# Third layer of a four-layer kernel: copies of the sums' bank and the output sum moved to the front of their pipeline step

**Trace summary.** One profiled execution on the slowest core, in us unless ns is written; L12 is line 12 of the kernel. 1 busy time (PEld: TensorE's weight loads), 2 busy tenths in 40 slices (PEclk: granted clock), 3 DMA queues, 4 the chain that ended last, 5 costly groups with the idle time before them and its releaser, 6 DMA issues. The chain is left out here.

```text
span 9845.8 us, 141494 instructions
## 1 busy us (share of the span) xinstructions
PE 8108.7 (82%) x35042; PEld 2751.7 (28%) x35042; DVE 7794.0 (79%) x9341; ACT 7518.2 (76%) x8315; POOL 6167.6 (63%) x3354
## 2 busy tenths in 40 slices
PE   5999999999999995306888888888888888882788
PEld 2333333333333331101222222222222222220233
DVE  6777777777777776866888888888888888884787
ACT  4766666666666664556999999999999999992887
POOL 3555555555555553006988988988888898892111
PEclk9999999999999998658999999999999999996899
DMA  2000000000000001253223223223223223325554
GB/s 85 13 12 11 11 13 11 12 11 11 13 11 12 11 9 77 89 181 95 59 62 69 60 62 70 62 60 69 64 58 69 67 58 65 68 58 136 133 138 120
DMA packets 258449, 565.42 MB, mean 57 GB/s; under 512 B 71659, under 2 KB 179787, under 8 KB 244183
## 3 DMA queue, kind: packets, MB, share of 16 engines
q1 hardware_dynamic: 221746, 536.51, 22.4%
q0 software_dynamic: 35744, 17.87, 1.0%
HBM read 367.15 MB, written 186.72 MB: 56 GB/s over the span
## 5 line engine op out<-in xcount | busy, mean ns | idle before, releaser
L1226 POOL TENSOR_TENSOR l_a<-l_a 128x1018 f32<-128x1018 f32 x2117 | 3919.3, 1883 | 520.7 <-ACT l_a L1389 520.7
L1351 DVE TENSOR_TENSOR l_r<-l_pps,l_a 128x509 f32<-128x509 f32 x4234 | 2655.2, 680 | 553.6 <-PE l_pps L1239 522.3
L1389 ACT ACTIVATE l_a<-l_a 128x2036 f32<-128x2036 f32 x1194 | 2269.2, 1901 | 22.4 <-ACT l_a L1382 22.2
L1382 ACT ACTIVATE l_a<-l_qps 128x1018 f32<-128x1018 f32 x1593 | 1606.6, 1018 | 403.3 <-PE l_qps L1239 397.3
L1239 PE MATMUL l_qps<-l_mv,wst 123*128 123x509 bf16 x4248 | 1292.3, 386 | 690.5 <-DMA l_mv<-pw 408.6
L599 POOL TENSOR_TENSOR a_pr<-a_pr 128x768 f32<-128x768 f32 x384 | 896.4, 2334 | 798.0 <-DVE a_pr L537 782.2
L1239 PE MATMUL l_pps<-l_mv,wst 123*128 123x509 bf16 x4234 | 1343.1, 384 | 27.1 <-DVE l_r L1351 19.2
L1292 PE MATMUL l_aux<-l_r,l_sums 128*32 128x509 f32 x8448 | 1159.0, 615 | 178.8 <-ACT l_cs L1412 118.4
L675 ACT ACTIVATE a_g<-a_fps 128x512 f32<-128x512 f32 x1152 | 645.4, 595 | 744.7 <-PE a_fps L419 624.2
L1357 DVE TENSOR_SCALAR l_a<-l_qps 128x1018 int32<-128x1018 int32 x796 | 961.3, 1208 | 9.6 <-PE l_qps L1239 8.0
L537 DVE TENSOR_TENSOR a_pr<-a_qkv,a_at 128x768 f32<-128x768 f32 x576 | 855.1, 1537 | 2.2
(11 more groups left out here) (180 smaller groups left out, 11912.3 us busy)
## 6 DMA issues: line engine op xcount, KB each, us to landing
l_mv<-pw SPq DMA_DIRECT2D x1608, 79.5 KB
l_gx<-g SPq DMA_DIRECT2D x66, 1040.0 KB
l_sh<-planes SPq DMA_DIRECT2D x536, 127.2 KB, 6.5
planes<-l_s SPq DMA_DIRECT2D x66, 1018.0 KB, 4.6
a_xt<-g SPq DMA_DIRECT2D x192, 160.0 KB, 3.3
pw<-pw_hi SPq DMA_DIRECT2D x20, 1000.0 KB
pw<-pw_mid SPq DMA_DIRECT2D x20, 1000.0 KB
pw<-pw_lo SPq DMA_DIRECT2D x20, 1000.0 KB
```

The costliest lines, as they stand in the source:

```text
L1226: g.tensor_tensor(a, a, a, ALU.mult).then_inc(sq_p, 1)
L1351: v.tensor_tensor(to, pps[:, (2 * m + h) % P_BANKS, 0:SUB], pair_of(A, m)[:, h, :], ALU.mult).then_inc(mul_done, 1)
L1382: s_.activation(pair_of(A, s), q, ACT.Abs).then_inc(abs_a, 1)
L1389: s_.activation(a, a, ACT.Abs_reciprocal_sqrt, bias=1.0).then_inc(root_done, GROUP)
```

**Timings so far.**

- time, median of 3: 9840.27 us (9829.57 to 9864.85)
- profiled execution, its own time: 9847.68 us
- profiled execution, span: 9845.8 us
- PE busy in the span: 8108.7 us (82%)
- DVE busy: 7794.0 us (79%)
- ACT busy: 7518.2 us (76%)
- POOL busy: 6167.6 us (63%)
- third layer, matmuls into `aux` start: 4524.4 to 8945.9 us

**Computes.**

```
wins = jnp.stack([xp[:, :, i:i + H, j:j + W] for i in range(K) for j in range(K)])
pw = wins[..., None] ** jnp.arange(DEG_P, dtype=x.dtype)
P = jnp.einsum('pbchwi,fcpi->fpbchw', pw, A)
Q = 1.0 + jnp.abs(jnp.einsum('pbchwi,fcpi->fpbchw', pw[..., 1:1 + DEG_Q], Bc))
out = jnp.sum(P / Q, axis=(1, 3))
```

**Modification.** The three operations that read `aux` outside the main chain go from the end of their step to its start, in the same step: on VectorE the sum of the output `add`, on ScalarE the copy of the sums (`S`) and the copy of the centre tap (`CS`). Their waits and arguments stay as they were, and the step numbers too. Nothing is added or taken away.

```diff
--- before.py
+++ after.py
@@ -1335,6 +1335,11 @@
                     v.tensor_tensor(O[:, k, :], aux[:, 0:SUB], CS[:, c, :], ALU.add).then_inc(o_added, 1)
 
                 def step(it, s):
+                    m = s - LAG_LATE
+                    sub, n = divmod(m, NPAIR2)
+                    u, j = divmod(sub, NSUB)
+                    if m >= 0 and n == CPAIR and j == 2:
+                        add(u % 2, (u + 1) % 3, it * BODY + u + 1, it * BODY + u + 2, (it * (BODY // 2) + u // 2) * (NSUB * 16))
                     m = s - LAG_MUL
                     if m >= 0:
                         sub, n = divmod(m, NPAIR2)
@@ -1356,13 +1361,6 @@
                         q = qps[:, 2 * (s % Q_PAIRS):2 * (s % Q_PAIRS) + 2, 0:SUB]
                         v.tensor_scalar(pair_of(A, s).bitcast(I32), q.bitcast(I32), 0x7FFFFFFF, None,
                                         ALU.bitwise_and).then_inc(abs_v, 1)
-                    m = s - LAG_LATE
-                    if m < 0:
-                        return
-                    sub, n = divmod(m, NPAIR2)
-                    u, j = divmod(sub, NSUB)
-                    if n == CPAIR and j == 2:
-                        add(u % 2, (u + 1) % 3, it * BODY + u + 1, it * BODY + u + 2, (it * (BODY // 2) + u // 2) * (NSUB * 16))
 
                 run_steps(dve, step)
                 add(0, (NSUP - 2) % 3, NSUP + 1, NSUP + 2, NSUP // 2 * (NSUB * 16))
@@ -1375,6 +1373,20 @@
                 act.wait_ge(cleared, 3)
 
                 def step(it, s):
+                    m = s - LAG_COPY
+                    sub, n = divmod(m, NPAIR2)
+                    u, j = divmod(sub, NSUB)
+                    if m >= 0 and n == 7:
+                        act.wait_ge(summed, it * (len(BURSTS) * SUBS) + len(BURSTS) * (sub + 2))
+                        if j == 0:
+                            act.wait_ge(s_stored, it * (BODY * 16) + 16 * (u + 2))
+                        s_.activation(S[:, u % 2, j * SUB:(j + 1) * SUB], aux[:, 0:SUB], ACT.Copy).then_inc(s_copied, 1)
+                    m = s - LAG_LATE
+                    sub, n = divmod(m, NPAIR2)
+                    u, j = divmod(sub, NSUB)
+                    if m >= 0 and n == CPAIR and j == 3:
+                        act.wait_ge(c_made, it * BODY + u + 2)
+                        s_.activation(CS[:, u % 3, :], aux[:, 0:SUB], ACT.Copy).then_inc(c_copied, 1)
                     if s % CYCLE in abs_act:
                         act.wait_ge(q_made, it * STEPS + s + 1)
                         act.wait_ge(mul_done, it * (2 * STEPS) + 2 * (s + 1))
@@ -1392,24 +1404,6 @@
                         a = pair_of(A, m)
                         act.wait_ge(root_done, it * STEPS + m // GROUP * GROUP + GROUP)
                         s_.activation(a, a, ACT.Square).then_inc(sq_a, 1)
-                    m = s - LAG_COPY
-                    if m < 0:
-                        return
-                    sub, n = divmod(m, NPAIR2)
-                    u, j = divmod(sub, NSUB)
-                    if n == 7:
-                        act.wait_ge(summed, it * (len(BURSTS) * SUBS) + len(BURSTS) * (sub + 2))
-                        if j == 0:
-                            act.wait_ge(s_stored, it * (BODY * 16) + 16 * (u + 2))
-                        s_.activation(S[:, u % 2, j * SUB:(j + 1) * SUB], aux[:, 0:SUB], ACT.Copy).then_inc(s_copied, 1)
-                    m = s - LAG_LATE
-                    if m < 0:
-                        return
-                    sub, n = divmod(m, NPAIR2)
-                    u, j = divmod(sub, NSUB)
-                    if n == CPAIR and j == 3:
-                        act.wait_ge(c_made, it * BODY + u + 2)
-                        s_.activation(CS[:, u % 3, :], aux[:, 0:SUB], ACT.Copy).then_inc(c_copied, 1)
 
                 run_steps(act, step)
```

**Estimate beforehand.** The prediction saw no saturated engine, only idle time from mutual waits, including on the sums' single bank. Gains of 113, 20 and 0 us made 133, less 13 gave 120: 9720 us, range 9680 to 9785.

**Effect.** Run time went down by 1.7%.

With the three readers first in their step the kernel takes 9679.09 us (median of four, 9659.51 to 9703.57) against 9847.66 us before on the same chip (median of four): ratio 0.9832, 95% interval 0.9809 to 0.9854, about 169 us less. The median lies 0.9 us under the low end of the range that was given, 9680.

A forecast was written before the change was run, and what follows sets the result against it.

The forecast's parts named there:

- No engine is saturated, the waits on the single bank are the room: Third layer: four engines busy 873 to 919.5 of 1000 us; the rest is mutual waiting, partly on the sums' single bank.
- The centre copy gives 2.05 us in 55 supertiles, 113 us: ScalarE, centre copy put first: idle start to next absolute value takes 3.5 us instead of 5.55, 55 times, 113 us.
- The output sum gives a third of its 57.7 us of waiting, 20 us: VectorE's output sum put first: a third of TensorE's 57.7 us in 66 waits is saved, 20 us.
- The step that failed: Output sum on VectorE: comes earlier by two multiplications but delays them by its own length, so only a third counts.
- The copies of the sums give zero: ScalarE's copies of the sums put first: awaited only steps later, so counted as zero.
- Awaited only steps later: Copies of the sums on ScalarE: their results are needed only steps later, hence a gain of zero.
- 13 us off, for the other engines have little room: Whole kernel: 13 us taken off the 133 us sum because other engines have little room, leaving 120.
- The way in which the time could have ended on the other side: 264 sum copies and 66 output sums each delay TensorE 0.5 us: 165 us against 113, about 9892 us; slower, chance 0.03.

**Why the time fell, and where the prediction was right and wrong.**

The main cause: the centre copy stood behind a root of 1.89 us on ScalarE, though neither needs the other, while TensorE waited 2.15 us for that copy and ScalarE in turn for TensorE. With that copy alone in first place the kernel took 9704.45 us against 9854.85 (ratio 0.9837, 0.9816 to 0.9858), about the change's 0.9832 (0.9809 to 0.9854). That the two come out so near is partly chance: by the periods the output sum adds 51 us, and the copies of the sums take 31 away again. The period is the time of one supertile, from one centre copy to the next; 55 of the 65 periods hold no turn of the loop.

- **No engine is saturated, the waits on the single bank are the room.** Right. With TensorE, VectorE and GpSimd busy 873 to 888 of 1000 us and ScalarE 919.5, taking one circular wait away shortened every supertile, and the four engines are now at 903 to 958.
- **The centre copy gives 2.05 us in 55 supertiles, 113 us.** Right in mechanism and near in size: alone, it shortened the period from 65.41 to 63.19 us, 55 x 2.22 = 122 us. Put between absolute value and root, behind the 1.02 us of the absolute value alone, it still gave 1.78 us a supertile, so the root was the cost.
- **The clock, a term that was missing.** In 24 of the 55 periods the granted clock of TensorE fell from 1.00 to 0.50 (2.4 to 1.2 GHz) right behind that wait, for about three us, and the period was 67.0 us and more instead of 65.4: 40 us in all, a term that the forecast left out; the one supertile whose rows it used is of the short kind. With TensorE's wait filled by eight unneeded matmuls and nothing else changed, none of the 24 was left and the kernel was faster, ratio 0.9971 (0.996 to 0.9983). This is shown for the idle time as a condition. It isn't shown what picks the supertiles: with the output sum alone moved, the same 118.4 us of waiting led to 13 falls only. The Trainium skill ("TensorE: Matmul & The Clock Gate", section "A second HAM failure mode: psum-queue depth-cycling") says that frequent short idle times between groups of matmuls make the clock swing between its two rates; the granted clocks of 0.50 and 1.00 here agree.
- **The output sum gives a third of its 57.7 us of waiting, 20 us.** Mis-sized. Alone it gave 78 us (ratio 0.9924, 0.9907 to 0.9941), 45 of them by a period shorter by 0.81 us, 18 by eleven falls of the clock fewer and 11 at the turns of the loop. On top of the centre copy, with the copies of the sums last, the period fell from 63.19 to 62.39 us, 55 x 0.80 = 44 us, and the turns of the loop by 10 x 0.69 = 7. Of the 0.87 us that TensorE waited in each supertile nearly all came back. The step that failed was to charge the sum's own length of 0.68 us against the gain. VectorE had idled 0.37 us ahead of its products in that place, and with the sum alone in front of them that idle time was gone: part of the sum's length was taken in by it.
- **The copies of the sums give zero.** Right alone (ratio 0.9999, 0.9989 to 1.001), wrong beside the others: with them put back to the end of the step the kernel took 9641.23 us, ratio to before 0.979 (0.9773 to 0.9807), 38 us less than the change by the medians. In first place they no longer stand between an absolute value and the root that reads it, and twice a supertile 0.29 us of that dependence is bared. This cause is read from the timelines; no run moved those two copies alone. Alone, the move of all four lengthened the period by 0.13 us only. There ScalarE had more idle time to take it in: its waits for products of Q fell from 397.3 to 343.9 us in that trace. Awaited only steps later isn't true of all four either: the gather waits for the third two steps on, 64.3 us in all before, and with the copies of the sums alone in front that wait was gone, but TensorE waited 176.8 us for ScalarE's absolute values instead of 91.5.
- **13 us off, for the other engines have little room.** Wrong in reason and short in size. The gains of the two useful moves simply add up: 2.22 us a period for the centre copy and 0.81 for the output sum, each alone, against 3.02 for both, so scarce room on the other engines took nothing. What was lost is ScalarE's own order, 55 x 0.57 = 31 us.

The terms by the runs' periods: 122 for the centre copy, 40 for the clock, 51 for the output sum, less 31 for the copies of the sums, make 182 us for the profiled executions, which lie 188 apart, where the medians lie 169 apart. The forecast of 120 had the direction and the main term. It was short by 40 us for the clock, 31 for the output sum and 9 for the centre copy, and 18 too high where 13 were taken off and 31 were lost. That the time came out at the low end of the range and not well below it is thus partly luck: with the copies of the sums left at the end of the step it was 9641.23 us, 39 below the range. The way in which the time could have ended on the other side, reads at the front that hold the engines back by 0.5 us each, occurred in another form: half of the copies of the sums cost 0.29 us each inside ScalarE, and that was outweighed.

**What to carry to other kernels.**

In a pipeline whose engines run their steps in program order, put a short operation that another engine waits for ahead of a long one that it doesn't depend on, and judge it by the whole circle of waits: TensorE's wait of 2.15 us here came back as 2.2 us a supertile, while its waits of 0.97 us at the gather gave nothing when they alone were taken away. Don't move an operation that sits between two dependent ones of its own engine for no gain; it hides their latency. When periods of equal work differ, look at TensorE's granted clock behind its idle times.

**What the hardware showed that was not expected.**

- Idle times of 2.15 us, once in some 65 us and with TensorE busy 87% of the time, are followed in 24 of 55 cases by about three us at 1.2 GHz, each worth 1.6 us. Eight unneeded matmuls in that place (1.89 us) remove all 24.
- An instruction of ScalarE that reads what the one ahead of it wrote, and waits for it by a semaphore, starts 0.17 us after its end (6577.04 against 6575.85 + 1.02), where an independent one overlaps the end of its predecessor by 0.12 us (6575.85 against 6575.38 + 0.59). Both together are the 0.29 us that the copies of the sums hid.
